# Another order of the prologue of a gated recurrence on eight cores

### What does this kernel compute?

```python
vz, vr, vh = video @ C_z + b_z, video @ C_r + b_r, video @ C + b
xz, xr, xh = seq @ W_z, seq @ W_r, seq @ W          # for all steps
def step(h, xs):
    z  = sigmoid(xzt + h @ U_z + vz)
    r  = sigmoid(xrt + h @ U_r + vr)
    hh = tanh(xht + (r * h) @ U + vh)
    return (1 - z) * h + z * hh
x = x + all_h
```

### What was edited?

The loads come in the order small, c, u, x, w. All three gates' sums with c go into one bank and are made first; VectorE adds the bias to all of them as soon as they are there, and multiplies by the scales later, in one instruction for all three gates. Two memsets move from GpSimd to VectorE. In the prologue, four matmuls of zeros now stand between the bound and the products of chunk 0; before it was three in two places behind the bound. ScalarE scales u of Z after the seeds and the casts of w, seeds only R of chunk 1 in the prologue, H at the end of step 0 together with the cast of x of chunk 1, and Z in halves in steps 3 and 4. The low part of x of chunk 1 moves from VectorE to GpSimd, and the low parts of u for Z and H are made in two halves.

```diff
-MARKING, WARM_BOUND, WARM_V, WARM_XW = 8, 4, 1, 2
+MARKING, WARM_V, WARM_XW = 8, 2, 4
...
-        v_ps = [bank.rearrange("p (m b) -> p m b", m=NC) for bank in
-                (r_ps[:, 3:3 + NC * B], hh_ps[:, 0:NC * B], hh_ps[:, NC * B:2 * NC * B])]
+        v_ps = hh_ps[:, 0:3 * NC * B].rearrange("p (g m b) -> p g m b", g=3, m=NC)
...
+        U_LO_PARTS = {R: 1, Z: NC, H: NC}
...
         def _(sp):
+            sp.dma_start(small_sb[:], small).then_inc(small_loaded, 16)
+            for g in (Z, H, R):
+                sp.dma_start(c_raw[:, g], c_all[g]).then_inc(c_loaded[g], 16)
             for g in (R, Z, H):
                 sp.dma_start(u_raw[:, g], u_all[g]).then_inc(u_loaded[g], 16)
-            sp.dma_start(small_sb[:], small).then_inc(small_loaded, 16)
-            for g in (Z, H):
-                sp.dma_start(c_raw[:, g], c_all[g]).then_inc(c_loaded[g], 16)
             sp.dma_start(chunk_of(x_sb, 0), x[0]).then_inc(x_loaded[0], 16)
-            sp.dma_start(c_raw[:, R], c_all[R]).then_inc(c_loaded[R], 16)
...
+            pool.wait_ge(x_hi_ready, part_count(1))
+            nc.gpsimd.tensor_tensor(chunk_of(x_lo, 1), chunk_of(x_sb, 1), chunk_of(x_hi, 1).bitcast(F32),
+                                    ALU.subtract).then_inc(x_lo_ready[1], 1)
...
             mm.then_inc(banks_marked, 1)
-            for _ in range(WARM_BOUND):
+            for _ in range(WARM_V):
                 zeros(MARKED_LAST)
+
+            pe.wait_ge(small_loaded, 16)
+            for g in (Z, H, R):
+                mm = times_c(g)
+            mm.then_inc(v_summed, 1)
 
             pe.wait_ge(ones_ready, 2)
             nc.tensor.matmul(bound_ps, ones[:], least[:], start=True, stop=False)
             pe.wait_ge(u_max_ready, 3)
             nc.tensor.matmul(bound_ps, ones[:], u_max[:], start=False, stop=True).then_inc(bound_ready, 1)
-            pe.wait_ge(small_loaded, 16)
-            times_c(Z)
-            times_c(H)
-            for _ in range(WARM_V):
-                zeros(MARKED_LAST)
-
-            pe.wait_ge(exponent_ready, 1)
-            times_c(R)
             for _ in range(WARM_XW):
                 mm = zeros(MARKED_LAST)
             mm.then_inc(banks_marked, 1)
...
-            act.wait_ge(scales_ready, 3)
-            nc.scalar.activation(u_hi[:, Z], u_raw[:, Z], ACT.Copy, scale=scale_of(OF_U, Z)).then_inc(u_hi_ready[Z], 1)
             take_x_hi(0)
 
             act.wait_ge(banks_marked, 1)
             act.wait_ge(v_ready, 1)
             seed(0, Z)
+            seed(0, H)
             high_of_w(H)
-            seed(0, H)
+            seed(0, R)
             high_of_w(R)
-
-            act.wait_ge(v_ready, 2)
-            seed(0, R)
+            nc.scalar.activation(u_hi[:, Z], u_raw[:, Z], ACT.Copy, scale=scale_of(OF_U, Z)).then_inc(u_hi_ready[Z], 1)
             act.wait_ge(banks_marked, 2)
-            for g in (H, R, Z):
-                seed(1, g)
+            seed(1, R)
...
-                if t == 0:
-                    take_x_hi(1)
                 if t == 1:
                     take_minus_rh_hi(1)
                     estimate_hh(1)
                     seed_guess(0, skip=2)
+                if t == 3:
+                    seed(1, Z, 0, HALF)
+                if t == 4:
+                    seed(1, Z, HALF, HALF)
...
                 nc.scalar.activation(hh, sums(t, H), ACT.Tanh, scale=back_h).then_inc(terms_ready, 1)
+                if t == 0:
+                    take_x_hi(1)
+                    seed(1, H)
...
+            dve.wait_ge(v_summed, 1)
+            nc.vector.tensor_tensor(v_plain[:].rearrange("p g (m b) -> p (g m) b", m=NC),
+                                    v_ps.rearrange("p g m b -> p (g m) b"),
+                                    bias.rearrange("p g m -> p (g m)").unsqueeze(2).to_broadcast([P, 3 * NC, B]),
+                                    ALU.add).then_inc(v_plain_ready, 1)
...
             dve.wait_ge(scales_ready, 3)
+            nc.vector.tensor_tensor(v[:].rearrange("p g m b -> p g (m b)"), v_plain[:],
+                                    scales[:, OF_SUM].bitcast(F32).unsqueeze(2).to_broadcast([P, 3, NC * B]),
+                                    ALU.mult).then_inc(v_ready, 1)
             scaled(u_hi, u_raw, OF_U, R, u_hi_ready)
-            low_of_u(R)
-            make_v(slice(Z, H + 1), v_zh_ps, 2)
             dve.wait_ge(w_loaded[Z], 16)
             scaled(w_hi, w_raw, OF_SUM, Z, w_hi_ready)
-            make_v(slice(R, R + 1), v_ps[R], 3)
             low_of_w(Z)
             low_of_w(H)
+            low_of_u(R)
+            low_of_w(R)
             low_of_u(Z)
-            low_of_w(R)
...
-            dve.wait_ge(x_hi_ready, part_count(1))
-            for start in (0, HALF):
-                low_of_x(CHUNK + start, HALF)
```

More of the change, by code:

```diff
@@ L150, in gated_recurrence @@
         bound_ps = r_ps[:, 0:3]
-        v_ps = [bank.rearrange("p (m b) -> p m b", m=NC) for bank in
-                (r_ps[:, 3:3 + NC * B], hh_ps[:, 0:NC * B], hh_ps[:, NC * B:2 * NC * B])]
-        v_zh_ps = hh_ps[:, 0:2 * NC * B].rearrange("p (g m b) -> p (g m) b", g=2, m=NC)
+        v_ps = hh_ps[:, 0:3 * NC * B].rearrange("p (g m b) -> p g m b", g=3, m=NC)
         def sums(t, g):
@@ L262, in part_count, with seeded_count @@
             return c + 1 if c < 2 else 2 * c
+        def seeded_count(c, g):
+            return part_count(c) + (g == Z and c > 0)
         x_plus_s_ready = sem("x_plus_s_ready")
@@ L287, in gated_recurrence @@
         HALVED_BEFORE = {44, 45, *range(50, 58)}
-        X_LO_COUNTS = (1, 2) + tuple(sum(start // CHUNK == c for start, _ in X_LO_PIECES.values())
+        X_LO_COUNTS = (1, 1) + tuple(sum(start // CHUNK == c for start, _ in X_LO_PIECES.values())
                                                   for c in (2, 3))
@@ L343, in _ @@
         def _(pool):
-            nc.gpsimd.memset(ones[:], 1.0).then_inc(ones_ready, 1)
-            nc.gpsimd.memset(least[:], 2.0**(U_TOP - U_BITS_MAX) / P).then_inc(ones_ready, 1)
             nc.gpsimd.memset(frames[:], 0.0).then_inc(frames_ready, 1)
@@ L406, in project @@
                         if part == HI_HI:
-                            pe.wait_ge(seeded[g], part_count(c))
+                            pe.wait_ge(seeded[g], seeded_count(c, g))
                             if g == R or c == 0:
@@ L436, in times_c @@
                     for k in range(NC):
-                        mm = nc.tensor.matmul(v_ps[g][:, m], c_raw[:, g, k, m * P:(m + 1) * P], cond_t[:, k],
-                                              start=(g != H and m + k == 0), stop=(k == NC - 1),
+                        mm = nc.tensor.matmul(v_ps[:, g, m], c_raw[:, g, k, m * P:(m + 1) * P], cond_t[:, k],
+                                              start=(g == Z and m + k == 0), stop=(k == NC - 1),
                                               skip_group_check=True)
-                mm.then_inc(v_summed, 1)
+                return mm
             for n in range(MARKING):
@@ L467, in _ @@
             project(0, FIRST_PRODUCTS[R]).then_inc(r_projected, 1)
-            pe.wait_ge(v_plain_ready, 2)
+            pe.wait_ge(exponent_ready, 1)
             nc.tensor.matmul(r_guess_half, zero.to_broadcast([P, P]), zero.to_broadcast([P, 256]),
@@ L473, in _ @@
             pe.wait_ge(u_hi_ready[R], 1)
-            pe.wait_ge(u_lo_ready[R], 1)
+            pe.wait_ge(u_lo_ready[R], U_LO_PARTS[R])
             pe.wait_ge(h_made, h_hi_count(0))
@@ L481, in _ @@
                 pe.wait_ge(u_hi_ready[g], 1)
-                pe.wait_ge(u_lo_ready[g], 1)
+                pe.wait_ge(u_lo_ready[g], U_LO_PARTS[g])
             times_u_framed(1, Z, u_hi, "h_hi")
@@ L650, in low_part @@
                                                in1=hi, op0=ALU.mult, op1=ALU.subtract).then_inc(ready[g], 1)
+            nc.vector.memset(ones[:], 1.0).then_inc(ones_ready, 1)
+            nc.vector.memset(least[:], 2.0**(U_TOP - U_BITS_MAX) / P).then_inc(ones_ready, 1)
             for g in (R, Z, H):
@@ L672, in _ @@
                                         ALU.add).then_inc(scales_ready, 1)
[L674 to L684, removed]
-            def low_of_u(g):
-                low_part(u_lo, u_raw, OF_U, g, u_hi[:, g], u_hi_ready, u_lo_ready)
+            def low_of_u(g):
+                dve.wait_ge(u_hi_ready[g], 1)
+                for k in range(NC) if U_LO_PARTS[g] > 1 else (slice(0, NC),):
+                    nc.vector.scalar_tensor_tensor(out=u_lo[:, g, k], in0=u_raw[:, g, k], scalar=scale_of(OF_U, g),
+                                                   in1=u_hi[:, g, k], op0=ALU.mult, op1=ALU.subtract
+                                                   ).then_inc(u_lo_ready[g], 1)
             def low_of_w(g):
```

### Where does the old version spend its time?

The page is one execution under the profiler, slowest core; times in us unless marked ns, Lnnn a source line. Parts: engine busy times, 40 slices in busy tenths (PEclk is TensorE's granted clock), DMA queues, the critical chain, the costliest instruction groups (busy, mean ns, idle before and its releaser), DMA issues.

```text
span 138.3 us, 6824 instructions; the slowest of 8 cores (136.3 to 138.4 us)
## 1 busy us (share of the span) xinstructions
PE 128.2 (93%) x2721; PEld 106.5 (77%) x2721; DVE 116.9 (84%) x739; ACT 101.1 (73%) x545; POOL 5.7 (4%) x12
## 2 busy tenths in 40 slices
PE   7749999999999999999999999999999888889881
PEld 2249897878888878888788888888888677777771
DVE  0462847989999899999899999899999899998993
ACT  3022944888787888888888888887878888878771
POOL 8005200000000000000000000000000000000000
PEclk9975579999999999999999999999999999999999
DMA  4979400000000020000000020000000020000100
GB/s 116 163 188 367 157 0 5 5 5 5 0 5 5 2 79 4 5 5 0 7 5 0 5 83 2 5 0 5 5 0 7 7 76 5 0 5 7 57 5 19
DMA packets 2911, 4.90 MB, mean 35 GB/s; under 512 B 704, under 2 KB 832, under 8 KB 2880
## 3 DMA queue, kind: packets, MB, share of 16 engines
q1 hardware_dynamic: 2880, 4.48, 11.6%
HBM read 3.43 MB, written 1.05 MB: 32 GB/s over the span
## 4 chain that ended last, share of the span: by engine, by line
DVE 77%; PE 10%; DMA 5%; issue 3%; ACT 2%; SPq 1%
DVE row L712 13%; DVE frames L706 13%; DVE rh_row L712 11%; DVE y_sb L734 8%; DVE terms L706 7%; DVE q_guess L706 5%; DMA c_raw<-c 5%; DVE minus_s L726 5%; DVE h_wide L706 5%; PE pre L418 4%; DVE minus_s_guess L726 4%; DVE q L706 4%; PE hh_ps L437 3%; DVE x_lo L742 2%; ACT rh_terms L543 1%
## 5 line engine op out<-in xcount | busy, mean ns | idle before, releaser
L373 PE MATMUL pre<-frames,u_lo 128*128 128x48 f16 x756 | 46.0, 184 | 3.4 <-ACT hh_guess L539 3.4
L373 PE MATMUL pre<-frames,u_hi 128*128 128x48 f16 x756 | 46.0, 184 | 0.2 <-DVE frames L706 0.2
L373 PEld LDWEIGHTS pre<-frames,u_lo 128*128 128x128 f16 x756 | 32.0, 96 | 11.1 <-ACT hh_guess L539 10.0
L373 PEld LDWEIGHTS pre<-frames,u_hi 128*128 128x128 f16 x756 | 32.0, 96 | 4.5 <-DVE frames L706 0.3
L712 DVE TENSOR_TENSOR_SCAN rh_row<-h_wide,rh_terms 128x64 f16<-128x64 f32 x63 | 18.4, 292 | 2.0 <-ACT rh_terms L602 1.7
L712 DVE TENSOR_TENSOR_SCAN row<-factors,terms 128x64 f16<-128x64 f32 x62 | 18.1, 292 | 2.1
L633 ACT ACTIVATE r_guess<-r_ps 128x32 f32<-128x32 f32 x62 | 12.3, 198 | 10.0 <-PE r_ps L396 4.1
L543 ACT ACTIVATE rh_terms<-frames 128x32 f32<-128x32 f16 x63 | 14.6, 232 | 3.8 <-DVE frames L706 0.3
L629 ACT ACTIVATE terms<-pre 128x32 f32<-128x32 f32 x64 | 12.8, 200 | 6.2 <-PE pre L418 1.2
L396 PE MATMUL r_ps<-frames,u_hi 128*128 128x48 f16 x248 | 16.8, 186 | 0.0
L365 PE MATMUL pre<-rh_row,u_hi 128*128 128x16 f16 x252 | 16.2, 172 | 0.3 <-DVE rh_row L712 0.3
(11 more groups left out here) (65 smaller groups left out, 231.0 us busy)
## 6 DMA issues: line engine op xcount, KB each, us to landing
x_sb<-x_t SPq DMA_DIRECT2D x4, 256.0 KB, 8.1
u_raw<-u SPq DMA_DIRECT2D x3, 256.0 KB, 3.5
c_raw<-c SPq DMA_DIRECT2D x3, 256.0 KB, 6.6
w_raw<-w SPq DMA_DIRECT2D x3, 256.0 KB, 8.0
out<-y_sb SPq DMA_DIRECT2D x3, 256.0 KB, 2.4
out<-y_sb SPq DMA_DIRECT2D x1, 192.0 KB, 1.9
out<-y_sb SPq DMA_DIRECT2D x1, 48.0 KB, 1.6
small_sb<-small SPq DMA_DIRECT2D x1, 19.0 KB, 4.9
```

Source lines behind the costliest of these rows:

```text
L373: mm = nc.tensor.matmul(out_wide, weights[:, g, k, m * P:(m + 1) * P], framed[name][:, k, part], start=False, stop=False, skip_group_check ...
```

### How fast was the old version?

| what | us |
|---|---|
| median of 3 runs | 140.25 (139.84 to 141.2) |
| the profiled execution: time, span of its slowest core | 140.19, 138.3 |
| spans of the 8 cores | 136.3 to 138.4 |
| busy in the span: PE, DVE, ACT, POOL | 128.2, 116.9, 101.1, 5.7 |

### What was predicted before the run?

Bound by a chain of short pieces on several engines, after the prologue by the recurrence. First-step gain of 1 to 2.2 us, seeds giving back some 0.3, was summed as 140.25 - 1.5 = 138.7 us, range 136.8 to 140.4.

### Faster or slower?

The kernel now needs 1.5% more time.

The changed kernel takes 142.22 us (median of 4, 141.04 to 142.61) against 140.05 us (median of 4, one run more than in the table before), a ratio of 1.0152 with a 95% interval of 1.0114 to 1.019. It is 1.5% slower, outside the range that was forecast, and on the other side.

A forecast was written before the change was run, and what follows sets the result against it.

The forecast's parts named there:

- The sums with c leave the chain of TensorE.: Prologue: c sums need only c and cond, which now load first; expected done by about 8 us, at full clock.
- The last u arrives at about 10.3, and its maximum ends at about 11.: Prologue loads: the last u takes x's former place, sixth large load; x had let its cast start at 10.26.
- From there to the scales 1.0 us, and then to the products of chunk 0 another 1.4, so that they start at about 13.4.: Prologue: scales at about 12.0, fillers hold TensorE until 13.1, products start at about 13.4, 1.5 us ahead of 14.90.
- Behind the products all stays as it was.: After the prologue: the change leaves the recurrence's 64 steps nearly as they were; no term for a loss before the first scan.
- TensorE's low clock moves by a microsecond or two, and the products still gain.: TensorE idles from about 8 to 11; similar low stretch, moved at most a microsecond or two; first step gains 1 to 2.2 us.
- The strongest way to the other side: Later idle time puts the low clock over chunk 0's products and first step; with seeds in ScalarE's steps, 141.8 us.
- Seeds in steps 3 and 4 give back 0.3 us.: Recurrence steps 3 and 4: seeds of chunk 1 moved there give back some 0.3 us of the gain.
- the gain of 1 to 2.2 us: At the first step: the gain expected from the earlier start of the products, with the low clock stretch allowed for.

### Why was the prediction wrong?

The forecast was 138.7 us, 1.5 less than before, and the kernel took 142.22. **The main cause: the new order puts GpSimd's two subtractions of x, of 1.26 to 1.28 us each, beside VectorE instructions that the first step waits for, and each holds one of these up for 0.9 to 1.1 us.** With both collisions taken away (the low part of x of chunk 0 made on VectorE, the low part of u of H made before the first step) and the rest of the new order kept, the kernel took 139.61 us, 2.6 us less. (On two of its eight cores, not the slowest, the second subtraction still held up another VectorE instruction, by 1.0 us.) With one part of the change alone put into the kernel before (x of chunk 1 cast behind the first tanh, its low part on GpSimd), which brings the second collision, that kernel took 141.59 us instead of 140.01.

Point by point:

- *The sums with c leave the chain of TensorE.* Right: the chain of waits has none of them. But they were not all done by about 8 us at full clock: on the slowest core TensorE waited 0.83 and 1.45 us for the loads of the second and third gate, and the last of them ran from 9.08 to 10.97, at a granted clock of 0.50. That cost nothing, as the last maximum of u ended later, at 11.84.
- *The last u arrives at about 10.3, and its maximum ends at about 11.* Right on most cores: the ends were 10.21 to 11.84 us, against 5.86 to 7.96 before. But the slowest core sets the time, and there it was 0.8 us later than forecast. That is part of the 0.9 us by which the kernel without the two collisions (139.61 us) still misses the forecast: on its slowest core the last maximum ended at 11.74 and the products of chunk 0 started at 14.59.
- *From there to the scales 1.0 us, and then to the products of chunk 0 another 1.4, so that they start at about 13.4.* **This step failed.** It took the durations of the rows before for instructions that now run at another moment. GpSimd's low part of x of chunk 0 starts when x is cast, at 11.7 to 12.6 us. Before, VectorE idled for most of that time on seven of eight cores; on the eighth its product of v took 1.07 us instead of 0.23. Now VectorE's scales, its product of v or a cast run at that moment, and on every core one of them ends just behind GpSimd. On the slowest core the scales took 1.23 us instead of 0.31. A cast of u beside GpSimd's own cast added 0.43 us more (0.91 instead of 0.48). The products started at 13.8 to 15.7 us, against 13.3 to 15.0 before. With this subtraction on VectorE they started 2.84 us behind the last maximum on six of eight cores instead of 3.4 to 3.9, and the time fell to 141.16 us.
- *Behind the products all stays as it was.* **This was the larger miss**, and it was taken for granted. x of chunk 1 is now cast right behind the first tanh, and GpSimd's subtraction of it starts within 0.04 us of VectorE's low part of u of H. That takes 1.97 to 1.99 us instead of 0.74, TensorE waits for it, and the first scan of the recurrence comes 2.17 to 2.47 us behind the end of the products of chunk 0 (by the start of the zeros matmul that follows them) instead of 1.33. With that low part made earlier the 1.33 us came back on all eight cores, and the time fell to 140.74 us. The diff shows the move of work to GpSimd, and the prediction has no term for what VectorE does at that moment.
- *TensorE's low clock moves by a microsecond or two, and the products still gain.* The low stretch did move: on the slowest core the clock came back after 21 us. The strongest way to the other side was said to be this, with 141.8 us. The number is near, but the reason was another one: without the collisions the low stretch is still there, and the time is 139.61 us. What the clock adds is a second stretch. Where TensorE waited about 1 us for the low part of u, the clock fell again inside the steps on 8 of 24 profiled cores (1 in the changed kernel, 3 with the first collision alone taken away, 4 in the kernel before with the second one added), and the steps took 0.6 to 1.7 us longer there. In the profiled executions of the three kernels without such a wait it fell on none of 24. That the wait brings it on is likely by this count and not shown: in the executions that were only timed, with the low part of u of H made early, 12 of 72 cores had a mean clock of 0.943 to 0.951, which may be a second stretch or one long stretch ahead of the steps, as on the slowest core of the changed kernel (0.951).
- *Seeds in steps 3 and 4 give back 0.3 us.* Not seen: from the first scan to the end it is 115.5 to 115.8 us before and after, where the clock did not fall again. The sum did not take it off either: the middle of the gain of 1 to 2.2 us that it names, less 0.3, would have been 1.3 us and not 1.5.

The Trainium skill, page "SBUF — State Buffer", section "Who interferes with whom", states that a VectorE instruction with two SBUF inputs, or one in a two-port mode, and a GpSimd instruction that reads SBUF shut each other out, the second waiting for the whole of the first. The trace agrees for GpSimd's subtraction: the VectorE instruction beside it ends 0.03 to 0.7 us behind it, on every core. It does not agree in size for GpSimd's cast of u with one tensor input: on the slowest core, inside its 1.89 us, VectorE's cast of u took 0.91 us instead of 0.48, its cast of w 0.47, and a low part of w with two tensor inputs, begun 0.44 us before its end, 0.75 as the later ones, so only 0.43 us were lost. Where VectorE made the low part of x of chunk 0, also from two tensor inputs, it took 0.68 us and began 0.54 us before the end of GpSimd's cast (in the kernel before, a chunk's low part took VectorE 0.76 us in two halves). The measurement decides.

What stays open: with both collisions gone the gain over the kernel before is 0.4 us by the timed runs (0.1 to 0.7% at 95%), while the profiled slowest core is 1.2 us shorter (137.2 and 138.4). Over all executions, 10 and 25, the median span of the slowest core is 137.75 and 138.2 us, so most of those 1.2 us is scatter. The share of the cast of u on GpSimd was not taken out by itself.

### What carries over to other kernels?

When a change moves work to GpSimd, or moves the moment at which a GpSimd instruction is released, look in the timeline at what VectorE does at that new moment; here a subtraction of 1.27 us off the chain put 0.9 to 1.1 us on VectorE's critical work, twice. A sum of durations from the trace before holds only for instructions that keep the same neighbours. And look at the clock behind a new wait of TensorE: behind one of about 1 us it fell again on 8 of 24 profiled cores, which cost 0.6 to 1.7 us more there.

### What did the runs show of the hardware?

A GpSimd subtraction of 128x512 float32 (1.27 us) made one VectorE instruction at the same time longer by 0.9 to 1.1 us; it did so even to an instruction of 128x3 elements, 1089 ns instead of 153. GpSimd's cast of 128x512 with one tensor input (1.57 to 1.91 us) made a VectorE cast of 128x512 at the same time longer by up to 0.46 us (0.94 instead of 0.48).

The record of the granted clock can miss a stretch: on core 0 of the changed kernel it says 1.00 throughout (mean 0.999), but groups of four products took 1.05 us each there from 16.65 to 20, as on core 1 at 0.50, and 0.64 us later on.
